# Grouped attention: scale in the rotation tables, negated maximum as bias, normalising product on ScalarE

### What does this kernel compute?

```python
def _L1_xattn_ref(query, key, value, position_ids, src_mask, Wq, Wk, Wv, Wo):   # H, KVH, D = 32, 8, 128
    q = (query @ Wq).reshape(nb, q_len, H, D).transpose(0, 2, 1, 3)
    k = (key @ Wk).reshape(nb, q_len, KVH, D).transpose(0, 2, 1, 3)
    v = (value @ Wv).reshape(nb, q_len, KVH, D).transpose(0, 2, 1, 3)
    q = q * cos + _rotate_half(q) * sin
    k = k * cos + _rotate_half(k) * sin
    ...
    scores = jnp.einsum('bhqd,bhkd->bhqk', q, k) / jnp.sqrt(jnp.float32(D))
    scores = jnp.where(mask == 0, jnp.float32(-1000000000.0), scores)
    attn = jax.nn.softmax(scores, axis=-1)
    x = jnp.einsum('bhqk,bhkd->bhqd', attn, v)
    return x.transpose(0, 2, 1, 3).reshape(nb, q_len, H * D) @ Wo
...
x = x + _L1_xattn_ref(_layernorm(x, axis=-1), ctx_4096, ctx_4096, pos_BxS2, mask_BxSxS2_ik0, ...)
```

### Which lines change?

The tables of cosines and sines are multiplied by 128 ** -0.25 as they are copied from PSUM, so that queries and keys carry the scale together. The exponential takes the negated maximum itself as bias, and VectorE's scaling of it (L1150) is gone, with its tile. VectorE still takes the reciprocal of the sums, but its product with the probabilities (L1160) becomes four activations on ScalarE, one for each head, with the reciprocal as the scale of each row. In ScalarE's order they stand after the copy of values and before the copy of the transposed probabilities. The fill value of masked scores loses its division by the scale.

```diff
             for n in range(4):
                 act.wait_ge(S["table_ready"], n + 1)
-                nc.scalar.copy(a["cos" if n < 2 else "sin"][...], ps[:, n % 2, :]).then_inc(S["table_copied"], 1)
+                nc.scalar.mul(a["cos" if n < 2 else "sin"][...], ps[:, n % 2, :],
+                              float(P) ** -0.25).then_inc(S["table_copied"], 1)
...
             def step(g, b, project):          # ScalarE
                 t = 8 * g + b
                 slot = b % 2
-                act.wait_ge(S["bias_ready"], t + 1)
+                act.wait_ge(S["top_ready"], t + 1)
                 after_first(act, S["pt_ready"], t - 1)
                 for h in range(R):
                     nc.scalar.activation(prob[:, slot, h, :], ps[:, S_BANK, h * P:(h + 1) * P], ACT.Exp,
-                                         bias=bias[:, slot, h:h + 1], scale=scale,
+                                         bias=negmax[:, slot, h:h + 1],
                                          accum_out=total[:, slot, h:h + 1]).then_inc(S["exp_ready"], 1)
                 if b < 4:
                     copy_v(g, b + 4)
                 elif project:
                     copy_v(g + 1, b - 4)
+                act.wait_ge(S["inv_ready"], t + 1)
+                for h in range(R):
+                    normal = nc.scalar.activation(prob[:, slot, h, :], prob[:, slot, h, :], ACT.Identity,
+                                                  scale=inv[:, slot, h:h + 1])
+                normal.then_inc(S["prob_ready"], 1)
                 act.wait_ge(S["pt_ready"], t + 1)
                 after_first(act, S["ot_ready"], t - 1)
                 nc.scalar.copy(probT[:, slot, :], ps[:, PT_BANK, :]).then_inc(S["pt_copied"], 1)
...
             def step(g, b, project, last):    # VectorE
...
+                after_first(dve, S["exp_ready"], R * (t - 1))
                 nc.vector.tensor_reduce(negmax[:, slot, :], scores, AX.X, ALU.max, negate=True)\
-                  .then_inc(k.dve_own, 1)
-                dve.wait_ge(k.dve_own, own + 2)
-                after_first(dve, S["exp_ready"], R * (t - 1))
-                nc.vector.tensor_scalar(bias[:, slot, :], negmax[:, slot, :], scale, None, ALU.mult)\
-                  .then_inc(S["bias_ready"], 1)
+                  .then_inc(S["top_ready"], 1)
...
                 dve.wait_ge(S["exp_ready"], R * (t + 1))
-                nc.vector.reciprocal(inv[:, slot, :], total[:, slot, :]).then_inc(k.dve_own, 1)
-                dve.wait_ge(k.dve_own, own + 3)
-                nc.vector.tensor_tensor(prob[:, slot, :, :], prob[:, slot, :, :],
-                                        inv[:, slot, :].unsqueeze(2).to_broadcast([P, R, P]), ALU.mult)\
-                  .then_inc(S["prob_ready"], 1)
+                after_first(dve, S["prob_ready"], t - 1)
+                nc.vector.reciprocal(inv[:, slot, :], total[:, slot, :]).then_inc(S["inv_ready"], 1)
...
-            link(nc.vector.memset(fill[:, :], -1e9 / scale))
+            link(nc.vector.memset(fill[:, :], -1e9))
```

More of the change, by code:

```diff
@@ L726, in _ @@
                 act.wait_ge(S["table_ready"], n + 1)
-                nc.scalar.copy(a["cos" if n < 2 else "sin"][:, n % 2 * HALF:(n % 2 + 1) * HALF], ps[:, n % 2, :])\
-                  .then_inc(S["table_copied"], 1)
+                nc.scalar.mul(a["cos" if n < 2 else "sin"][:, n % 2 * HALF:(n % 2 + 1) * HALF], ps[:, n % 2, :],
+                              float(P) ** -0.25).then_inc(S["table_copied"], 1)
         @block.vector
@@ L813, in grouped_attention @@
     HALF = TOK // 2
-    scale = 1.0 / float(np.sqrt(HD))
     cos, sin, mask, wk, wv, piece = (a[n] for n in ("cos", "sin", "mask", "wk", "wv", "piece"))
@@ L829, in grouped_attention @@
         negmax = k.sb(ctx, "a1_negmax", [P, 2, R])
-        bias = k.sb(ctx, "a1_bias", [P, 2, R])
         total = k.sb(ctx, "a1_total", [P, 2, R])
@@ L838, in grouped_attention @@
             "qk_ready",
-            "turned", "rotated", "v_ready", "v_copied", "s_ready", "bias_ready", "exp_ready", "prob_ready",
+            "turned", "rotated", "v_ready", "v_copied", "s_ready", "top_ready", "exp_ready", "inv_ready", "prob_ready",
             "pt_ready", "pt_copied", "ot_ready", "ot_copied", "y_ready", "y_added",
@@ L1108, in _ @@
             own0 = link.n + 2
-            OWN = 3
+            OWN = 1
             def turn(g, half, h):
```

### What does the profiler show before the change?

One profiled execution on the slowest core, in us unless ns is written; L12 is line 12 of the kernel. 1 busy time (PEld: TensorE's weight loads), 2 busy tenths in 40 slices (PEclk: granted clock), 3 DMA queues, 4 the chain that ended last, 5 costly groups with the idle time before them and its releaser, 6 DMA issues. The chain is left out here.

```text
span 1326.1 us, 17472 instructions
## 1 busy us (share of the span) xinstructions
PE 1192.5 (90%) x5814; PEld 857.6 (65%) x5814; DVE 893.8 (67%) x1561; ACT 419.5 (32%) x1129; POOL 494.6 (37%) x476
## 2 busy tenths in 40 slices
PE   5968598899999999999999999759999799887876
PEld 4856454678777777877777777536788455443543
DVE  5656754877777777777777777544654669737995
ACT  4342121133232232323223232335232144411553
POOL 3084443543443444344344432102120213353551
PEclk8989899899999999999999999979999989988998
DMA  6000240100101010100101000042000300000001
GB/s 231 1 1 1 94 153 17 55 29 29 33 28 37 24 40 24 32 32 25 39 24 40 24 24 1 1 155 102 0 1 0 123 1 1 1 0 1 1 1 64
DMA packets 22713, 49.23 MB, mean 37 GB/s; under 512 B 4289, under 2 KB 5314, under 8 KB 21250
## 3 DMA queue, kind: packets, MB, share of 16 engines
q1 hardware_dynamic: 22658, 48.53, 11.0%
HBM read 46.42 MB, written 2.10 MB: 37 GB/s over the span
## 5 line engine op out<-in xcount | busy, mean ns | idle before, releaser
L901 POOL TENSOR_TENSOR a_qT<-a_turned 128x512 f32<-128x512 f32 x64 | 81.5, 1273 | 271.6 <-DVE a_turned L1121 271.6
L1060 ACT ACTIVATE a_prob<-ps,a_bias 128x128 f32<-128x128 f32 x256 | 90.5, 366 | 174.6 <-DVE a_bias L1150 174.6
L44 PE MATMUL ps<-a_xT,a_wq 128*128 128x512 f32 x288 | 126.1, 438 | 2.7 <-issue 2.6
L44 PE MATMUL ps<-a_wo,a_oT 128*128 (+1 forms) x256 | 112.5, 440 | 10.7 <-DVE a_oT L56 10.7
L1143 DVE COPY_PREDICATED ps<-a_hidden,a_fill 128x512 f32<-128x512 int32 x64 | 71.7, 1121 | 67.3 <-issue 65.3
L46 PE MATMUL ps<-a_xT,a_wq 128*128 128x512 f32 x288 | 114.9, 399 | 0.0
L45 PE MATMUL ps<-a_xT,a_wq 128*128 128x512 f32 x288 | 114.8, 399 | 0.0
L46 PE MATMUL ps<-a_wo,a_oT 128*128 (+1 forms) x256 | 102.3, 399 | 0.0
L45 PE MATMUL ps<-a_wo,a_oT 128*128 (+1 forms) x256 | 101.3, 396 | 0.0
L127 POOL TENSOR_SCALAR varpe<-meanvar 128x1 f32<-128x1 f32 x64 | 30.1, 470 | 184.8 <-DVE meanvar L122 184.8
L1001 PEld LDWEIGHTS ps<-a_kT,a_qT 128*128 128x128 f32 x512 | 66.3, 192 | 41.3 <-issue 38.6
(11 more groups left out here) (322 smaller groups left out, 2871.6 us busy)
## 6 DMA issues: line engine op xcount, KB each, us to landing
a_piece<-in_a_wq SPq DMA_DIRECT2D x32, 256.0 KB, 2.6
a_piece<-in_a_wo SPq DMA_DIRECT2D x32, 256.0 KB, 3.0
f_whole<-in_f_w SPq DMA_DIRECT2D x6, 1024.0 KB, 5.8
ctxT<-in_ctxT SPq DMA_DIRECT2D x3, 1024.0 KB, 9.0
x<-in_x SPq DMA_DIRECT2D x8, 256.0 KB, 8.4
f_w<-in_f_w SPq DMA_DIRECT2D x2, 1024.0 KB, 7.3
a_wk<-in_a_wk SPq DMA_DIRECT2D x8, 256.0 KB, 2.7
a_wv<-in_a_wv SPq DMA_DIRECT2D x1, 2048.0 KB, 12.2
```

The lines of the kernel that those rows point to most:

```text
L44: nc.tensor.matmul(out, weights[HI], moving[HI], start=first, stop=False)
L901: nc.gpsimd.tensor_tensor(dst, turned[:, slot, 0, :], turned[:, slot, 1, :], ALU.add)\
L1060: nc.scalar.activation(prob[:, slot, h, :], ps[:, S_BANK, h * P:(h + 1) * P], ACT.Exp, bias=bias[:, slot, h:h + 1], scale=scale, accum_out ...
```

### How long did it take before?

| | us |
|---|---|
| median of 3 runs (lowest, highest) | 1328.69 (1328.65, 1328.93) |
| the profiled execution: its own time, its span | 1328.0, 1326.1 |
| busy in the span: TensorE matmuls, VectorE, ScalarE, GpSimd | 1192.5, 893.8, 419.5, 494.6 |
| exponentials L1060, 256 in all, mean of one | 0.366 |
| copy of values L1052, 64 in all, mean of one | 0.267 |
| mask L1143, 64 in all, mean of one | 1.121 |

### What was predicted before the run?

TensorE was taken as the limit, busy 79.55 of 80 us; +29 us for 60 steps, +1 for the first, about +1 for the last four, less some 3 and about 1 coming back, gave 1355.5 us, range 1343 to 1366.

### Faster or slower?

The edit cost 1.1% of the run time.

| | before | changed |
|---|---|---|
| median (lowest, highest), 4 runs each | 1328.67 (1326.82, 1328.93) | 1342.66 (1339.4, 1345.64) |
| the profiled execution: its own time, its span | 1328.0, 1326.1 | 1345.64, 1343.9 |
| busy: TensorE matmuls, VectorE, ScalarE, GpSimd | 1192.5, 893.8, 419.5, 494.6 | 1199.6, 796.8, 497.3, 482.9 |

The ratio is 1.0108 with a 95% interval of 1.0078 to 1.0137: the changed kernel is slower by 14.0 us. VectorE lost 97 us of work, ScalarE gained 78, and the kernel got longer.

A forecast was written before the change was run, and what follows sets the result against it.

The forecast's parts named there:

- The main cause: Four ScalarE activations behind the copy of values: probabilities ready at 545.84 to 545.91, 0.4 to 0.5 us after transposes started before.
- The length of the product: ScalarE's four normalising activations: 1.28 us together, taken from four of the same size with per-row scale elsewhere in the kernel.
- The cost of a step: Late transposes plus about 0.05 us for their late weight loads: some 0.48 us in 60 steps, +29 us.
- What comes back: VectorE 1.1 us a step lighter: some 3 us off the scores' wait for queries, about 1 before the last output products.
- the first and the last four: First step, no output products to hide behind: +1 us; last four, without the copy, pay the longer product: about +1.
- The other side: Activations overlap, ending within 0.6 us behind the copy; TensorE never waits, about 1325 us; chance of faster 0.05.

### Why was the prediction right, and where a size was off?

**The main cause, as forecast.** The changed kernel is 14.0 us slower (1342.66 against 1328.67 us) because four normalising activations, 1.28 us together, stand on ScalarE behind a copy that waits for TensorE's own value projection. In an ordinary step of the kernel before, the transposes of the probabilities start 1.12 us after that copy starts, and in the changed one 1.49 us after it. All 64 steps of the changed kernel have such a wait, and TensorE bounds them: it is busy 79.55 of 80 us there in the kernel before. With the four activations put ahead of the copy, and nothing else altered, the kernel took 1318.70 us; with two of them left out, in the old place, 1313.85 us. With the product alone moved and the rest as before it took 1341.30 us: that move is the whole loss. With the product back on VectorE and the rest as in the change it took 1319.82 us.

**The length of the product.** It was taken from four activations of the same size with a scale per row elsewhere in the kernel, 1.28 us together, and that is what it measured. The Trainium skill, ScalarE: Activation LUTs, section "What ACT_TABLE_LOAD costs", gives 186 ns plus 0.833 ns an element, 93 ns more for each operand that is read per row, and an overlap of 93 ns between neighbours; an estimate from that page is 386 ns for one and 1.27 us for four. The trace agrees: 393 ns is the mean of one, 1.28 us the four. The copy ahead of them was counted with 0.2 to 0.27 us, and from its start to that of the activations it was 0.16 us.

**The cost of a step, a little too high.** The forecast was 0.48 us in 60 steps, 29 us. Eight steps take 76.1 us where the transposes almost never wait for the probabilities (the kernel with two activations) and 79.4 us in the changed kernel, so the cost is 3.3 us in 8, or 0.41 us a step, about 25 us in 60.

**What comes back, too low: this is the term that was mis-sized.** VectorE's lighter load was forecast to give back 3 us of the scores' wait on the rotated queries and 1 us at the end of the attention. The 1 us came as forecast (that wait of TensorE's matmuls went from 10.7 to 9.9 us). But the kernel before stood at 77.5 us for 8 steps, 1.4 us above the 76.1 us floor, which is some 10 us over the 60 steps, and all of that came back. The 3 us were taken from TensorE's matmul waits, which list 5.4 us on the queries and 0.9 us on the product; the weight loads had further waits (2.8 us on the queries, 6.5 us on the product), and part of the delay stood in no named wait. The 1.4 us lie in the steps of blocks b = 0, 1 and 4 of each group of eight: they took 12.46, 9.11 and 12.66 us before, against 12.10, 8.64 and 12.08 us at the floor. In step b = 1 of the kernel before it looks like this in the timeline:

```profile
578.87 1.29 POOL L56 TENSOR_TENSOR a_wq<-a_piece,a_wq 128x512 fp32r<-128x512 f32 x1
579.00 1.71 DVE L1143 COPY_PREDICATED ps<-a_hidden,a_fill 128x512 f32<-128x512 int32 x1 [1.07 <-issue]
...
583.52 0.69 DVE L1160 TENSOR_TENSOR a_prob<-a_prob,a_inv 128x512 f32<-128x512 f32 x1
...
584.27 0.42 PEld L140 LDWEIGHTS ps<-ident,a_prob 128*128 128x128 f32 x4 [0.45 <-DVE a_prob L1160]
584.27 0.66 PE L140 MATMUL ps<-ident,a_prob 128*128 128x128 f32 x4
```

The mask takes 1.71 us beside a GpSimd operation instead of 0.69 us, what VectorE does behind it is late by as much, and the transposes start right behind the product. That step took 9.11 us, and 9.09 us after the change: it had been waiting already, and one wait took the place of another. In the steps b = 0 and 4 the scores waited for the last rotated queries. First the kernel before, then the changed one, around the start of a step b = 0:

```profile
564.31 1.27 POOL L901 TENSOR_TENSOR a_qT<-a_turned 128x512 f32<-128x512 f32 x1 [4.59 <-DVE a_turned L1121]
564.58 1.02 PE L1019 MATMUL ps<-a_probT,a_v 128*128 128x512 f32 x2
...
565.72 1.15 PE L1001 MATMUL ps<-a_kT,a_qT 128*128 128x128 f32 x8
```

```profile
574.28 1.29 POOL L899 TENSOR_TENSOR a_qT<-a_turned 128x512 f32<-128x512 f32 x1 [5.34 <-DVE a_turned L1124]
...
576.06 1.02 PE L1017 MATMUL ps<-a_probT,a_v 128*128 128x512 f32 x2
...
576.92 1.05 PE L999 MATMUL ps<-a_kT,a_qT 128*128 128x128 f32 x8
```

Before, the rotation ends at 565.58 and the scores start at 565.72, 1.14 us behind the start of the product with the values; after, it is done 1.35 us ahead of them and they follow in 0.86 us. At the start of a step b = 4 of the kernel before the same distance is 1.33 us:

```profile
603.40 1.27 POOL L901 TENSOR_TENSOR a_qT<-a_turned 128x512 f32<-128x512 f32 x1 [4.59 <-DVE a_turned L1121]
603.48 1.02 PE L1019 MATMUL ps<-a_probT,a_v 128*128 128x512 f32 x2
...
604.81 1.15 PE L1001 MATMUL ps<-a_kT,a_qT 128*128 128x128 f32 x8 [0.31 <-POOL a_qT L901]
```

So about 25 us minus 10 us makes the +14 us, where 29 us for the steps, 2 us for the first and the last four, and minus 4 us had been forecast. Those 2 us can't be told apart: the first step lost 1.8 us but had gained 1.7 us ahead of it, and the last four were 3.1 us longer, 2.9 of them in a step that ran partly at the lower clock. The direction and the mechanism were right. The size was not: 27 us were forecast and 14 us came, and both mis-sized terms erred to the same side, so nothing cancelled. The forecast of 1355.5 us was 13 us too high, and the measured 1342.66 us stand at the very edge of its range of 1343 to 1366 us, 0.3 us below the lower end.

**The other side.** The way in which the kernel would have been faster, activations that end within 0.6 us behind the copy, is real: it is what the kernel with two of four does (the two end 0.59 us after the copy's end, and it took 1313.85 us). The four of 1.28 us don't do it in that place, but they needn't stand there.

**What stays open.** With the activations ahead of the copy the kernel took 4.9 us more than with two in the old place; eight of its steps are 0.5 us longer, and its last four took 37.1 us against 32.3 us in the profiled executions. The first lies in steps b = 3 and 7 (8.85 and 8.95 us), where the transposes wait again for a short time; that the mask, which again runs long in this kernel (0.97 us on average), is the reason wasn't tested. Of the second, 3.1 us lie in the very last step (10.87 against 7.80 us), which ran at a granted clock of 0.50 from 860 to 864 us, where the other kernel's ran at 1.00; why the clock differed is open, and so is the rest. Nor was it tried why the clock rose later in the profiled execution of the changed kernel (4.7 us, ahead of the changed instructions); the spread of its four runs, 6.2 us, is of that size.

### What carries over to other kernels?

Moving work to an idler engine can pay only if it lands in the right place of that engine's order, and only if it shortens something that the bounding engine waits for: here the product in its best place on ScalarE (1318.70 us) gained nothing clear of noise over the product on VectorE (1319.82 us). To find the place, count from the event that releases the instruction ahead of it, here a copy that the bounding engine itself releases, and put what that engine wants first in front. Two orders of the same instructions lay 24 us apart. To size what a lighter engine gives back, don't add up the named waits of one row; compare the lengths of the repeated steps, and take the excess of the long ones over the shortest of their kind. That is a lower bound: here it would have given 0.65 us in 8 steps (9.11 over 8.66 and 12.66 over 12.46 us), about 5 us of the 10, because both kinds of long step waited in the kernel before.

### What did the runs show of the hardware that was not expected?

The mask (L1143, then L1146), 128x512 in PSUM from two operands in SBUF, took 694 to 1727 ns before and 694 to 721 ns after the change, by the tile view:

```profile
L1143 DVE COPY_PREDICATED ps<-a_hidden,a_fill x64: 694/1012/1727, 256.6 to 863.3; 128x512 f32<-128x512 int32 x64
```

```profile
L1146 DVE COPY_PREDICATED ps<-a_hidden,a_fill x64: 694/696/721, 260.5 to 884.1; 128x512 f32<-128x512 int32 x64
```

It lost 27 us of VectorE time in all (71.7 to 44.6 us) though its instruction is the same: in the changed kernel GpSimd's rotation and split come earlier relative to the scores and hardly run beside it. In the kernel before 61 of the 64 masks overlap a GpSimd operation by more than 0.05 us, in the changed one 4. The 42 masks of the kernel before that took over 0.75 us all began while a GpSimd operation was running. The 13 that began first took 0.69 to 0.70 us, and then it was GpSimd's operation that took 1.62 to 1.78 us instead of the 1.29 us that it has in the lines above. This is a matter of timing and not of a lighter VectorE alone: with the activations ahead of the copy, 43 masks were long again, up to 1.46 us. The Trainium skill, SBUF — State Buffer, section "SBUF: two separate sides", says that a VectorE operation with two SBUF inputs and a GpSimd operation that reads SBUF lock each other out, for the whole instruction. The trace agrees in the main: the 1.71 us mask above, started 0.13 us behind a GpSimd operation of 1.29 us, ended 0.55 us after that one's recorded end, and on its own takes 0.69 us. With the activations ahead of the copy all 43 long masks ended 0.54 to 0.56 us after such an end, wherever they had begun. So 0.14 us of a mask's 0.69 us is not added behind the other operation.
